# Attention outputs of three pairs of heads in one accumulator: three turns and divisions in place of eight

**Profile.** The page is one execution under the profiler, slowest core; times in us unless marked ns, Lnnn a source line. Parts: engine busy times, 40 slices in busy tenths (PEclk is TensorE's granted clock), DMA queues, the critical chain, the costliest instruction groups (busy, mean ns, idle before and its releaser), DMA issues.

```text
span 166.2 us, 3659 instructions; the slowest of 8 cores (164.3 to 166.2 us)
## 1 busy us (share of the span) xinstructions
PE 148.9 (90%) x1330; PEld 71.1 (43%) x1330; DVE 127.6 (77%) x238; ACT 118.0 (71%) x255; POOL 67.0 (40%) x147
## 2 busy tenths in 40 slices
PE   7979987879999999999999999999796999985983
PEld 2345644423333334334333333333343555774752
DVE  6579857989979797979979979988003578989653
ACT  3278687358999898998998988989975576233161
POOL 8546967825513541473375442200110003576000
PEclk9999889999999999999999999999999699999999
DMA  5998015554334437210221120000000000000001
GB/s 127 197 313 310 26 47 137 115 60 76 55 63 68 60 56 226 24 20 8 24 28 11 12 30 0 0 6 0 0 4 0 0 4 0 0 0 0 4 0 32
DMA packets 5668, 8.90 MB, mean 54 GB/s; under 512 B 1982, under 2 KB 3152, under 8 KB 5648
## 3 DMA queue, kind: packets, MB, share of 16 engines
q1 hardware_dynamic: 3652, 7.09, 16.5%
q0 software_dynamic: 1568, 1.38, 7.3%
q10 hardware_dynamic: 432, 0.20, 0.7%
HBM read 5.59 MB, written 0.33 MB: 36 GB/s over the span
## 4 chain that ended last, share of the span: by engine, by line
PE 56%; ACT 14%; DVE 11%; POOL 8%; issue 6%; DMA 4%; SPq 0%; DVEq 0%; ACTq 0%; POOLq 0%
PE psum L1453 17%; PE psum L1436 10%; PE psum L1400 9%; ACT probs L773 6%; DMA x<-in_x 4%; PE psum L1418 2%; PE psum L1637 2%; POOL kst L388 2%; PE psum L1465 2%; PE psum L1557 2%; ACT L635 2%; PE psum L1531 2%; DVE probs L1154 1%; POOL k_parts L470 1%; POOL probs L466 1%
## 5 line engine op out<-in xcount | busy, mean ns | idle before, releaser
L1000 DVE TENSOR_REDUCE mpart<-psum 128x1 f32<-128x1024 f32 x64 | 75.8, 1218 | 6.9 <-PE psum L1400 6.5
L773 ACT ACTIVATE probs<-psum 128x512 f32<-128x512 f32 x128 | 69.6, 596 | 8.9 <-PE psum L1436 6.4
L1453 PE MATMUL psum<-probs,v 128*32 128x256 f32 x512 | 40.0, 390 | 0.0
L1436 PE MATMUL psum<-qmx,kst 50*128 50x256 bf16 x256 | 25.0, 270 | 1.4 <-ACT probs L773 0.5
L1400 PE MATMUL psum<-kst,qst 50*128 50x512 bf16 x128 | 24.6, 386 | 0.3 <-ACT kst L678 0.2
L388 POOL DMA_DIRECT2D kst<-k_parts x42 | 24.4, 590 | 0.6 <-POOL k_parts L470 0.3
L521 POOL CAST nmax_p<-nmax 128x4 bf16<-128x4 f32 x16 | 3.2, 201 | 46.5 <-DVE nmax L1007 46.5
L1400 PEld LDWEIGHTS psum<-kst,qst 50*128 50x128 bf16 x128 | 6.1, 92 | 25.2 <-issue 22.3
L1453 PEld LDWEIGHTS psum<-probs,v 128*32 128x32 f32 x512 | 10.8, 108 | 12.4 <-issue 10.7
L1436 PEld LDWEIGHTS psum<-qmx,kst 50*128 50x128 bf16 x256 | 9.7, 93 | 12.1 <-ACT probs L773 6.7
L635 ACT ACT_TABLE_LOAD x8 | 10.3, 1283 | 2.3 <-issue 2.1
(11 more groups left out here) (219 smaller groups left out, 224.1 us busy)
## 6 DMA issues: line engine op xcount, KB each, us to landing
probs<-in_trig SPq DMA_DIRECT2D x4, 512.0 KB, 10.5
x<-in_x SPq DMA_DIRECT2D x4, 256.0 KB, 6.3
w_late<-in_w_late SPq DMA_DIRECT2D x1, 832.0 KB, 5.0
kst<-k_parts POOLq DMA_DIRECT2D x14, 48.0 KB, 2.7
kst<-k_parts SPq DMA_DIRECT2D x14, 48.0 KB
kst<-k_parts POOLq DMA_DIRECT2D x14, 32.0 KB, 2.7
kst<-k_parts SPq DMA_DIRECT2D x14, 32.0 KB
qst<-q_scratch SPq DMA_DIRECT2D x2, 168.0 KB
```

What stands on the lines that cost most here:

```text
L773: act.activation(probs[:, (h // 2) % 2, h % 2, KT_ITEM * g:KT_ITEM * (g + 1), :].rearrange("p t n -> p (t n)"), bank(n % SLOTS), ACT.Exp, ...
L1000: dve.tensor_reduce(mpart[:, h % 2, r % QT, r // QT:r // QT + 1], max_banks(i), AX_X, ALU.max).then_inc(max_taken, 1)
L1436: last = pe.matmul(bank((first + half) % SLOTS)[:, k * OWN:(k + 1) * OWN], kst[a:b, h, t * P:(t + 1) * P], qmx[a:b, h % 2, :], start=True, ...
L1453: last = pe.matmul(acc_strips(pair)[STRIP * s:STRIP * (s + 1), :], v32[:, t, 2 * pair + e, :], probs[:, pair % 2, e, t, :], start=(it == 0 ...
```

**Old kernel.**

- time, median of 3: 169.9 us (169.87 to 169.9)
- profiled execution: 168.08 us
- its span on the slowest core: 166.2 us
- spans of the 8 cores: 164.3 to 166.2 us
- PE, DVE, ACT, POOL busy: 148.9, 127.6, 118.0, 67.0 us
- DVE row maxima: 64 of 1218 ns, 75.8 us
- ACT exponentials: 128 of 596 ns, 69.6 us
- PE products with v: 512 in 40.0 us

**Reference program.**

```python
x = x + attn_a(layernorm(x))     # 2048 rows, 16 heads of width 8, softmax over all keys
x = x + ffn(layernorm(x))
x = x + attn_b(layernorm(x))     # attention between the 16 heads of one row
x = x + ffn(layernorm(x))
# attn_a: out[i, h] = sum_j exp(s[i, j]) v[j, h] / sum_j exp(s[i, j]); then out @ Wp + bp
```

**Patch.** Heads are grouped in turns of three, three and two pairs. All pairs of a turn add into the same accumulator: the weights of a pair are 32 columns of `v32` taken 0, 9 or 18 columns earlier, so its 9 rows land at rows 0, 9 or 18 of the strip, and zeros land elsewhere. Copy, turn, strip copy, sum, reciprocal and division are done once for each of the three turns, on wider tiles; the division is now two instructions, one for each 128 rows. `o_strips` and `o_sum` lie in parts of `x` that are no longer used. On VectorE the first reciprocal is at head 10, the second behind the loop of maxima.

```diff
+TURNS = ((0, 1, 2), (3, 4, 5), (6, 7))
+SHARED = 3
...
-        turns[first + GROUPS] = ("turn", pair)
+        if pair == TURNS[turn_of(pair)][-1]:
+            turns[first + GROUPS] = ("turn", turn_of(pair))
...
-            def divide(pair):
-                pool.wait_ge(o_rden_ready, pair + 1)
-                pool.tensor_tensor(
-                    attn[:, :, 2 * pair * HD:2 * (pair + 1) * HD].rearrange("p q (e d) -> p q e d", e=2),
-                    o_sum[:, :, :, 0:HD], o_rden[:].to_broadcast([P, QT, 2, HD]), ALU.mult).then_inc(attn_ready, 1)
+            def divide(turn):
+                pool.wait_ge(o_rden_ready, turn + 1)
+                for q in range(QT):
+                    pool.tensor_tensor(*divide_operands(turn, q), ALU.mult).then_inc(attn_ready, 1)
...
-                if h % 2 == 1 and h >= 5:
-                    add_strips((h - 5) // 2)
-                    divide((h - 5) // 2)
-            add_strips(PAIRS - 2)
-            divide(PAIRS - 2)
+                if h in (9, 15):
+                    add_strips((h - 9) // 6)
+                    divide((h - 9) // 6)
...
-                act.copy(o_strips[:], bank(n % SLOTS, 0, OWN).rearrange("p (q s e) -> p q s e", q=QT, e=STRIP)[:, :, :, 0:VW]
+                width = len(TURNS[turn]) * VW
+                act.copy(o_strips[:, :, :, 0:width],
+                         bank(n % SLOTS, 0, OWN).rearrange("p (q s e) -> p q s e", q=QT, e=STRIP)[:, :, :, 0:width]
...
-                elif o[0] == "pv" and o[2] == GROUPS - 1:
-                    copy_acc(o[1])
+                elif o[0] == "pv" and o[2] == GROUPS - 1 and o[1] == TURNS[turn_of(o[1])][-1]:
+                    copy_acc(turn_of(o[1]))
...
-                if h % 2 == 0 and h >= 6 and r == 1:
-                    recip_pair((h - 6) // 2)
+                if (h, r) == (10, 1):
+                    recip_turn(0)
...
-                        last = pe.matmul(acc_strips(pair)[STRIP * s:STRIP * (s + 1), :], v32[:, t, 2 * pair + e, :],
-                                         probs[:, pair % 2, e, t, :], start=(it == 0), stop=(it == GROUPS - 1))
+                        lead = STRIP * (2 * pair + e) - at
+                        last = pe.matmul(acc_strips(turn)[STRIP * s:STRIP * (s + 1), :],
+                                         v32[:, t].rearrange("p h v -> p (h v)")[:, lead:lead + STRIP],
+                                         probs[:, pair % 2, e, t, :], start=(pair == first and it == 0),
+                                         stop=(pair == last_pair and it == GROUPS - 1))
```

More of the change, by code:

```diff
@@ L116, in group_of, with turn_of @@
     return (2 * (j // 2) + half) * 2 + j % 2
+def turn_of(pair):
+    return next(n for n, pairs in enumerate(TURNS) if pair in pairs)
 def pe_order():
@@ L150, in pe_order @@
         order += products.get(q, [])
-    order.append(("turn", PAIRS - 1))
+    order.append(("turn", len(TURNS) - 1))
     return order
@@ L210, in build @@
         acc_sb = sb("acc_sb", [P, OWN])
-        o_strips = sb("o_strips", [P, QT, 4, VW])
-        o_sum = sb("o_sum", [P, QT, 2, VW])
-        o_rden = sb("o_rden", [P, QT, 2, 1])
+        o_strips = x[:, 2 * TPC:3 * TPC, :].rearrange("p n d -> p (n d)")[:, 0:QT * 4 * SHARED * VW].rearrange(
+            "p (q s v) -> p q s v", q=QT, s=4)
+        o_sum = x[:, 3 * TPC:, :].rearrange("p n d -> p (n d)")[:, 0:QT * 2 * SHARED * VW].rearrange(
+            "p (q e v) -> p q e v", q=QT, e=2)
+        o_rden = sb("o_rden", [P, QT, 2, SHARED])
         attn = sb("attn", [P, QT, P])
@@ L359, in nth, with acc_strips, strip_halves, head_sum @@
             return QT * (layer - 1) + t + 1
-        def acc_strips(pair):
-            return bank(ACC_BANK, (pair % 2) * OWN, (pair % 2 + 1) * OWN)
+        def acc_strips(turn):
+            return bank(ACC_BANK, (turn % 2) * OWN, (turn % 2 + 1) * OWN)
+        def strip_halves(turn):
+            width = len(TURNS[turn]) * VW
+            strips = o_strips[:, :, :, 0:width].rearrange("p q (e s) v -> p q e s v", s=2)
+            return o_sum[:, :, :, 0:width], strips[:, :, :, 0, :], strips[:, :, :, 1, :]
+        def head_sum(turn, a, b):
+            n = len(TURNS[turn])
+            return o_sum[:, :, :, 0:n * VW].rearrange("p q e (i v) -> p q e i v", v=VW)[:, :, :, :, a:b]
+        def rden(turn):
+            return o_rden[:, :, :, 0:len(TURNS[turn])].unsqueeze(4)
+        def divide_operands(turn, q):
+            n, first = len(TURNS[turn]), TURNS[turn][0]
+            out = attn[:, q, 2 * first * HD:2 * (first + n) * HD].rearrange("p (i e d) -> p e i d", i=n, e=2)
+            return out, head_sum(turn, 0, HD)[:, q], rden(turn)[:, q].to_broadcast([P, 2, n, HD])
         def qk_operands(t, a, b):
@@ L523, in split_max, with add_strips @@
                 pool.tensor_tensor(both[:, :, :, 1], wide, both[:, :, :, 0], ALU.subtract).then_inc(nmax_split, 1)
[L525 to L530, removed]
-            def divide(pair):
-                pool.wait_ge(o_rden_ready, pair + 1)
-                pool.tensor_tensor(
-                    attn[:, :, 2 * pair * HD:2 * (pair + 1) * HD].rearrange("p q (e d) -> p q e d", e=2),
-                    o_sum[:, :, :, 0:HD], o_rden[:].to_broadcast([P, QT, 2, HD]), ALU.mult).then_inc(attn_ready, 1)
+            def add_strips(turn):
+                pool.wait_ge(ring_taken, RING_AT["turn", turn] + 1)
+                if turn >= 1:
+                    pool.wait_ge(attn_ready, QT * turn)
+                pool.tensor_tensor(*strip_halves(turn), ALU.add).then_inc(o_summed, 1)
+            def divide(turn):
+                pool.wait_ge(o_rden_ready, turn + 1)
+                for q in range(QT):
+                    pool.tensor_tensor(*divide_operands(turn, q), ALU.mult).then_inc(attn_ready, 1)
             def mix_weight(i):
@@ L774, in exps, with copy_acc, copy_strips @@
                     "p t n -> p (t n)"), bank(n % SLOTS), ACT.Exp, scale=SCALE).then_inc(ring_taken, 1)
[L776 to L784, removed]
-                act.wait_ge(ring_ready, n + 1)
-                if pair >= 1:
-                    act.wait_ge(o_summed, pair)
-                act.copy(o_strips[:], bank(n % SLOTS, 0, OWN).rearrange("p (q s e) -> p q s e", q=QT, e=STRIP)[:, :, :, 0:VW]
+            def copy_acc(turn):
+                act.wait_ge(pv_done, GROUPS * (TURNS[turn][-1] + 1))
+                if turn >= 1:
+                    act.wait_ge(ring_ready, RING_AT["turn", turn - 1] + 1)
+                act.copy(acc_sb[:], acc_strips(turn)).then_inc(acc_copied, 1)
+            def copy_strips(turn):
+                n = RING_AT["turn", turn]
+                act.wait_ge(ring_ready, n + 1)
+                if turn >= 1:
+                    act.wait_ge(o_summed, turn)
+                width = len(TURNS[turn]) * VW
+                act.copy(o_strips[:, :, :, 0:width],
+                         bank(n % SLOTS, 0, OWN).rearrange("p (q s e) -> p q s e", q=QT, e=STRIP)[:, :, :, 0:width]
                          ).then_inc(ring_taken, 1)
@@ L1007, in join_max, with recip_turn @@
                 dve.tensor_reduce(nmax[:, h % 2, :], mpart[:, h % 2], AX_X, ALU.max, negate=True).then_inc(nmax_ready, 1)
[L1009 to L1013, removed]
+            def recip_turn(turn):
+                dve.wait_ge(o_summed, turn + 1)
+                if turn >= 1:
+                    dve.wait_ge(attn_ready, QT * turn)
+                dve.reciprocal(rden(turn), head_sum(turn, HD, VW)).then_inc(o_rden_ready, 1)
             for i in range(MAX_ITEMS):
@@ L1048, in _ @@
             halo_stats(1)
-            for pair in range(PAIRS - 3, PAIRS - 1):
-                recip_pair(pair)
+            recip_turn(1)
+            turn = len(TURNS) - 1
             dve.wait_ge(pv_done, GROUPS * PAIRS)
-            dve.wait_ge(ring_ready, RING_AT["turn", PAIRS - 2] + 1)
-            dve.tensor_copy(acc_sb[:], acc_strips(PAIRS - 1)).then_inc(acc_last, 1)
+            dve.wait_ge(ring_ready, RING_AT["turn", turn - 1] + 1)
+            dve.tensor_copy(acc_sb[:], acc_strips(turn)).then_inc(acc_last, 1)
             halo_normal(1)
[L1056 to L1065, removed]
+            dve.wait_ge(ring_taken, RING_AT["turn", turn] + 1)
+            dve.wait_ge(attn_ready, QT * turn)
+            dve.tensor_tensor(*strip_halves(turn), ALU.add).then_inc(o_summed, 1)
+            recip_turn(turn)
+            dve.wait_ge(o_rden_ready, turn + 1)
+            for q in range(QT):
+                dve.tensor_tensor(*divide_operands(turn, q), ALU.mult).then_inc(attn_ready, 1)
             def moments(layer, t, x_of):
@@ L1446, in product_v @@
                     pe.wait_ge(hp_ready, 1)
-                if it == 0 and pair >= 2:
-                    pe.wait_ge(acc_copied, pair - 1)
+                turn, at = turn_of(pair), VW * (pair - TURNS[turn_of(pair)][0])
+                first, last_pair = TURNS[turn][0], TURNS[turn][-1]
+                if it == 0 and pair == first and turn >= 2:
+                    pe.wait_ge(acc_copied, turn - 1)
```

(14 more changed lines are left out.)

**Predicted.** The prediction took TensorE's order to pace the loop over heads, with VectorE just behind. Its terms, 2.2 + 0.9 - 0.2 = 2.9 us, took 169.9 us to 167.0 us, range 165.5 to 168.7 us.

**After the run.** The edit saved 1.3% of the run time.

The kernel takes 166.72 us (median of 21 runs) against 169.71 us before (median of 21 runs). The ratio of the undisturbed runs is 0.9869, with a 95% interval of 0.9827 to 0.9911: 1.3% less time. Single runs spread over 3.6 us before and 3.0 us after, so the stretches of the trace are the finer measure here: within one kernel the middle stretches agree on all eight cores to 0.2 us or better.

What follows compares the result with a forecast made beforehand.

Steps and rivals of the forecast that it cites:

- Four turns in the loop: Loop over heads: four removed turns give 0.55 us each, bounded by 0.8 us each, together 2.2 us.
- The parts of a turn: Each removed turn gives back 0.41 us of TensorE, and on ScalarE 0.373 us accumulator copy and 0.244 us strip copy.
- The turn in the tail: Pair 6, where ScalarE and TensorE alternate: 0.9 us saved, from 0.41 us turn and both copies, little hidden.
- The last chain: Before the load of attn: wider strip copies and sums, one more VectorE instruction; estimated 0.3 us, partly hidden, counted 0.2 us against.
- Products with v as before: Products with v keep their count and shape, so they should cost the same.
- VectorE close behind TensorE: Loop over heads: TensorE sets the pace at 10.9 us a pair, VectorE just behind, needing 10.1 us.
- The rival: VectorE already paces the loop, nothing returns, and shifted weights or strided sums and divisions cost more: about 170.5 us; slower 0.05.

**Why the prediction was right.**

The main cause: TensorE's list sets the pace of most of the loop over heads, and each removed turn stood in it with two transposes (0.41 us) and, in three of the five, with a standstill of 0.36 us until ScalarE had copied the accumulator. Five turns fewer, four in the loop and one behind it, shorten the loop (first to last join of a head's maxima) from 84.3 to 82.1 us and the tail (from there to the copy of the last accumulator) from 9.4 to 8.6 us; with the five turns put back and nothing else the loop took 84.3 us, the tail 9.4 us and the kernel 169.99 us, beside 170.16 us for the kernel before.

- **Four turns in the loop, forecast 4 x 0.55 = 2.2 us: measured 2.2 us.** The mechanism held, TensorE as the pace with VectorE close behind. That the sum came out to a tenth is in part luck: 0.55 us was chosen under a bound of 0.8 us, for all four alike, and the parts are uneven. With the turns put back, the head in which the first turn falls (from one join to the next) grew by 0.74 us and that of the fourth by the same, the heads of the second by 0.49 us together, of the third by 0.25 us. The first and the fourth are the two with the standstill. With the second gone, VectorE no longer waits for TensorE in the first of its two heads; the third stands behind a wait of VectorE of 1.1 us for a sum of GpSimd, and with the turn gone VectorE waits only 0.07 us for TensorE there. In both, VectorE then sets the pace and hides part of what TensorE gives back; that this is why the third costs least was not tested by itself.
- **The parts of a turn.** The forecast gave each turn 0.41 us of TensorE and 0.62 us of copies on ScalarE, and took all turns for alike; the three turns that it read are ones with the standstill. The copies alone, put back without TensorE waiting for them, added 0.27 us to the whole loop. What else counts of them is the wait that the accumulator copy puts on TensorE, since the transposes read what it writes. Turns put back without that copy and wait made the loop 0.5 us shorter than whole turns, 0.25 us at each of the two with a standstill. The other 1.7 us are the transposes with their ring slot and strip copy. A stray matmul that delayed TensorE about as much as the transposes (0.41 and 0.43 us at the first turn) and had neither slot nor copy cost 1.3 us, so up to 0.4 us may be theirs; this stays open. The wait also keeps the products of the next pair, which stand behind the turn in TensorE's list, off the accumulator's bank while ScalarE reads it. In the trace those products start behind the copy (at the first turn put back, 53.71 us against its end at 53.23 us); no run here lets the two meet, so what that would do is not shown.
- **The turn in the tail, forecast 0.9 us: measured 0.77 us.** The step had 0.41 us of turn and both copies, "little hidden". That reason was wrong: ScalarE's copies alone took nothing there (8.6 us with and without them). The turn without its wait took 0.4 us, with it 0.8 us, so the tail too is TensorE's work and wait.
- **The last chain, forecast 0.2 us against: measured 0.00 us.** The wider copy and the second division are there (0.28 us and 2 instructions), but the load of attn on TensorE comes 2.51 us behind the accumulator copy after the change and 2.50 us before. From there on, the cores with an undisturbed clock run as before, up to the last addition 37.9 us behind the copy. The load waits behind TensorE's own four matmuls of x. The term was mis-sized: all of it was hidden, not part. Its error of 0.2 us and that of the tail, 0.1 us the other way, partly cancel in the sum.
- **Products with v as before: right.** 512 in 40.0 us before and after.
- **VectorE close behind TensorE.** The rival, that VectorE already paces the loop so that nothing comes back, was wrong, but VectorE isn't far off. With only the small sums and reciprocals put back, its waits for GpSimd made the loop 0.8 us longer, and with the turns there too they cost nothing on top: eight turns with three sums and eight turns with eight sums both take 84.3 us. So of the 2.2 us, 1.4 us come from the turns even if the sums stay, and the last 0.8 us only since the sums and their waits went with them. The forecast didn't name these waits (in the loop 3.4 us in four places before, 1.1 us in one after).

The sum was 2.9 us; the loop and the tail give 2.21 + 0.77 = 2.98 us, the medians of the times 169.71 - 166.72 = 2.99 us, and the ratio of 0.9869 some 2.2 us with an interval of 1.5 to 2.9 us. Why the ratio gives less was not settled; start and clock of single runs move the time by more than that.

**What to carry to other kernels.**

Where small outputs of several matmul groups are drained one by one, place them in one accumulator by shifting the columns of weights that already have zeros around them: here the matmuls cost the same (512 in 40.0 us before and after), and the drain is paid once. Price a drain on the engine whose list it stands in by what it delays there, its own work and the standstill for the copy ahead of it, and not by the busy time that it puts on engines with room: ScalarE's copies alone, 0.41 and 0.27 us each time, made the loop only 0.27 us longer. Look for the standstill at every place: here three of five had it. When two engines pace a loop nearly equally, put the parts back singly and together: here 2.2 us and 0.8 us apart made 2.2 us together. And do not read the gain off the waits of the engine behind: VectorE's waits for GpSimd fell by 2.3 us and those for TensorE not at all, though the turns alone bring the 2.2 us back.

**What the runs showed of the hardware.**

The clock of TensorE moved single cores by as much as the change did. In the profiled execution after the change, the windows of core 1 (stretch, its length, then busy time and instructions of PE, PEld, DVE, ACT and POOL, granted clock, DMA share and GB/s) show a fall, in the attention of the third layer; the second fence is core 5 of the same execution, at full clock:

```profile
146.00:148.00 2.00, 1.49 (x11) 1.28 (x11) 1.97 (x4) 0.16 (x1) 0.96 (x4) 0.92 0.00 0
148.00:150.00 2.00, 2.00 (x9) 1.78 (x10) 1.43 (x4) 0.00 (x0) 0.00 (x0) 0.50 0.00 0
150.00:152.00 2.00, 2.00 (x9) 1.57 (x9) 0.93 (x4) 0.29 (x1) 0.00 (x0) 0.50 0.00 0
152.00:154.00 2.00, 2.00 (x11) 2.00 (x11) 0.00 (x0) 0.00 (x0) 0.00 (x0) 0.50 0.00 0
154.00:156.00 2.00, 1.81 (x10) 0.98 (x9) 1.35 (x6) 0.67 (x3) 0.00 (x0) 0.87 0.00 0
```

```profile
146.00:148.00 2.00, 1.47 (x10) 1.26 (x10) 1.96 (x5) 0.16 (x1) 1.31 (x4) 1.00 0.00 0
148.00:150.00 2.00, 1.73 (x13) 1.38 (x14) 1.94 (x6) 0.00 (x0) 0.00 (x0) 1.00 0.00 0
150.00:152.00 2.00, 1.83 (x17) 1.59 (x15) 1.02 (x6) 0.43 (x2) 0.00 (x0) 1.00 0.00 0
```

From 148 to 152 us core 5 did 13 and 17 matmuls where core 1 did 9 and 9. The granted clock was 0.50 on core 1 there and 1.00 on core 5. Ahead of its fall core 1 was busy for 1.49 of 2 us, as core 5 was (1.47 of 2 us), which kept its clock. From the last accumulator copy to the end core 1 took 43.0 us and core 5 took 40.2 us: 2.8 us for one fall. In the kernel before, core 7 fell at 128 to 132 us and took 41.1 us. Four cores of the kernel after with no fall took 41.0 to 41.6 us, with the last addition 37.9 us behind the copy as elsewhere: there the end behind it came later. The kernel before also shows a granted clock of 0.81 on six cores, for 7 to 15 us between 17 and 35 us; the loop of the two on which it lasted into the loop took 84.5 us in place of 84.3 us. Since the time is that of the slowest of eight cores, such falls, and a start of the loop that varies from 30.0 to 32.3 us between cores and runs, blur differences of a per cent in the times; the loop and the tail differ by 0.2 us at most between the cores of a kernel.

A float matmul of 128x128 with the identity stands in the traces as two instructions and a transpose of the same shape as one: one of the former took 0.49 us, two of the former (four instructions) 0.71 us, and two of the latter (two instructions) 0.41 us.
